# Laying out two filter matrices in DRAM with one contiguous run per partition and load

## What was changed

On the host, W1 and W2 (39 x 128 rows of 128 numbers) are transposed to 128 rows of 39 x 128 numbers, so that row g of the array is what partition g of SBUF receives. A load of 13 features of W1 was 1664 runs of 512 bytes and is 128 runs of 6656 bytes; the two loads of W2 (28 and 11 features) go from runs of 512 bytes to 128 runs of 14336 and of 5632 bytes. Bytes, destinations, queues, order and waits are as before.

```diff
-            w2v = w2.rearrange("(f g) m -> g f m", g=128)
...
             sp.wait_ge(l0_steps, L0T * NBLK)
-            sp.dma_start(w2early.rearrange("g (f m) -> g f m", m=M), w2v[:, 0:W2_EARLY, :]).then_inc(w2a_in, 16)
+            sp.dma_start(w2early, w2[:, 0:W2_EARLY * M]).then_inc(w2a_in, 16)
...
             sp.wait_ge(c1_ready, NBLK * TILES - 1)
-            sp.dma_start(w2late.rearrange("g (f m) -> g f m", m=M), w2v[:, W2_EARLY:F, :]).then_inc(w2b_in, 16)
+            sp.dma_start(w2late, w2[:, W2_EARLY * M:F * M]).then_inc(w2b_in, 16)
...
             third = F * M // 3
-            w1v = w1.rearrange("(f g) m -> g f m", g=128)
-            w1raw_v = w1raw.rearrange("g (f m) -> g f m", m=M)
             for k in range(2):
-                act.dma_start(w1raw_v[:, 13 * k:13 * k + 13, :], w1v[:, 13 * k:13 * k + 13, :]).then_inc(w1_in[k], 16)
+                act.dma_start(w1raw[:, third * k:third * k + third], w1[:, third * k:third * k + third]).then_inc(w1_in[k], 16)
...
-            act.dma_start(w1raw_v[:, 26:F, :], w1v[:, 26:F, :]).then_inc(w1_in[2], 16)
+            act.dma_start(w1raw[:, 2 * third:F * M], w1[:, 2 * third:F * M]).then_inc(w1_in[2], 16)
...
+    def by_row(w):
+        return np.ascontiguousarray(w.reshape(F, 128, M).transpose(1, 0, 2).reshape(128, F * M))
...
-        "w1": arr["L0_rec_f1"],
-        "w2": arr["L0_rec_f2"],
+        "w1": by_row(arr["L0_rec_f1"]),
+        "w2": by_row(arr["L0_rec_f2"]),
```

## The computation

```python
e = jnp.stack([tbl_0[ids[:, 0]], ..., tbl_38[ids[:, 38]]], axis=1)      # 512 x 39 x 16
x0 = xk = e
for W in (f0, f1, f2):       # (39*39, 128), (128*39, 128), (128*39, 128)
    z = jnp.einsum('bfd,bgd->bfgd', x0, xk).reshape(b, f * g, d)
    cur = jnp.einsum('bpd,pm->bmd', z, W)
    outs.append(cur); xk = cur
z = jnp.sum(jnp.concatenate(outs, axis=1), axis=-1)
h = jnp.concatenate([z, dense_ctx], axis=1)
h = jnp.maximum(h @ W_top1 + b_top1, 0.0)
h = jnp.maximum(h @ W_top2 + b_top2, 0.0)
y = h @ W_top3
```

## The kernel as it stood

| what | value |
|---|---|
| time, median of 3 (lowest to highest) | 654.61 us (653.37 to 654.81) |
| time of the profiled execution | 655.92 us |
| its span | 653.9 us |
| busy share PE, DVE, ACT, POOL | 95%, 83%, 83%, 75% |
| mean granted clock of TensorE | 0.995 |
| DMA share in the stretches 0 to 4, 4 to 8, 8 to 12, 16 to 20 us | 0.47, 1.05, 1.16, 0.16 |
| GB/s in the same stretches | 110, 283, 282, 12 |
| gathers of tiles 0 and 1 issued until | 10.43 us, 14.19 us |
| first low part of W1 on VectorE (line 665) | at 16.55 us, 1.89 us long |
| ids: issued, waited for until | 0.74 us, 5.8 us |
| second part of W2 on the queue of SyncE: issued, first read by ScalarE | 595.32 us, 614.83 us |
| first part of W2: issued, first read by GpSimd | 555.68 us, 568.38 us |

### Its profile

The page is one execution under the profiler, slowest core; times in us unless marked ns, Lnnn a source line. Parts: engine busy times, 40 slices in busy tenths (PEclk is TensorE's granted clock), DMA queues, the critical chain, the costliest instruction groups (busy, mean ns, idle before and its releaser), DMA issues.

```text
span 653.9 us, 12272 instructions
## 1 busy us (share of the span) xinstructions
PE 623.1 (95%) x2653; PEld 485.2 (74%) x2653; DVE 539.6 (83%) x1221; ACT 539.7 (83%) x1881; POOL 491.4 (75%) x459
## 2 busy tenths in 40 slices
PE   0788899999999999999999999999999999999998
PEld 0466578888888888888888888888888888875673
DVE  0668779989898989898989889898989898998870
ACT  1446588989898989898989989898989898987762
POOL 5887879889898979898989898898988754241430
PEclk9989989999999999999999999999999999999999
DMA  8336432322223131223132313223230320402000
GB/s 219 66 72 125 118 81 44 69 56 53 71 40 84 16 90 28 75 45 80 42 83 43 82 42 63 61 53 71 38 87 10 91 72 1 115 1 75 4 0 1
DMA packets 65502, 40.32 MB, mean 62 GB/s; under 512 B 37486, under 2 KB 50480, under 8 KB 65482
## 3 DMA queue, kind: packets, MB, share of 16 engines
q1 hardware_dynamic: 54201, 35.37, 22.9%
q0 software_dynamic: 5184, 1.29, 2.2%
q10 hardware_dynamic: 6097, 3.44, 2.1%
HBM read 38.13 MB, written 1.94 MB: 61 GB/s over the span
## 4 chain that ended last, share of the span: by engine, by line
PE 88%; issue 4%; DVE 3%; ACT 2%; SPq 2%; DMA 1%; ACTq 0%; DVEq 0%
PE psa L935 13%; PE psa L931 13%; PE psa L932 13%; PE psd L931 8%; PE psd L935 8%; PE psd L932 8%; PE psg L905 5%; PE ps L869 4%; PE ps L868 4%; PE ps L870 3%; PE psg L999 1%; PE psg L993 1%; DVE cur L603 1%; DVE parts L632 1%; ACT parts L754 1%
## 5 line engine op out<-in xcount | busy, mean ns | idle before, releaser
L754 ACT ACTIVATE parts<-psa,x0c 128x128 f32<-128x128 f32 x1536 | 449.2, 457 | 60.5 <-PE psa L935 48.5
L632 DVE SCALAR_TENSOR_TENSOR parts<-psd,x0c,parts 128x128 f32<-128x128 f32 x960 | 266.2, 344 | 56.5 <-PE psd L935 50.4
L603 DVE TENSOR_REDUCE cur<-parts 128x64 f32<-128x1536 f32 x128 | 223.7, 1749 | 6.5 <-DVE parts L632 2.5
L931 PE MATMUL psa<-w1h,x1h 128*128 128x512 f32 x384 | 169.0, 440 | 3.4 <-ACT parts L754 2.8
L424 POOL TENSOR_TENSOR z0l<-pairs,z0h 117x512 fp32r<-117x512 f32 (+1 forms) x98 | 127.0, 1304 | 43.8 <-ACT z0h L707 43.1
L935 PE MATMUL psa<-w1h,x1l 128*128 128x512 f32 x384 | 152.8, 398 | 2.6 <-issue 2.6
L932 PE MATMUL psa<-w1l,x1h 128*128 128x512 f32 x384 | 151.6, 395 | 0.0
L405 POOL DMA_INDIRECT emb<-tables,idx x130 | 126.5, 973 | 23.9 <-issue 23.8
L414 POOL TENSOR_TENSOR pairs<-x0t,pairs 117x512 f32<-117x512 f32 (+1 forms) x98 | 127.0, 1305 | 1.7 <-DMA x0t<-x_rows 1.1
L931 PE MATMUL psd<-w1h,x1h 128*128 128x512 f32 (+1 forms) x256 | 100.8, 394 | 1.1 <-DVE parts L632 1.1
L935 PE MATMUL psd<-w1h,x1l 128*128 128x512 f32 (+1 forms) x256 | 97.6, 381 | 0.0
(11 more groups left out here) (106 smaller groups left out, 569.9 us busy)
## 6 DMA issues: line engine op xcount, KB each, us to landing
pairs<-x_rows SPq DMA_DIRECT2D x105, 156.0 KB
pairs<-x_rows SPq DMA_DIRECT2D x30, 234.0 KB
x0t<-x_rows SPq DMA_DIRECT2D x45, 78.0 KB
gram<-w ACTq DMA_DIRECT2D x3, 832.0 KB, 7.8
emb<-tables,idx POOLq DMA_INDIRECT x130
pairs<-x_rows_first SPq DMA_DIRECT2D x8, 136.5 KB
x_rows<-emb SPq DMA_DIRECT2D x13, 72.0 KB
wt_sb<-w_top SPq DMA_DIRECT2D x1, 768.0 KB, 6.3
```

What stands on the lines that cost most here:

```text
L603: return dve.tensor_reduce(cur1[:, t % 2, first:end], terms[:, first:end, :, :], AX.XY, ALU.add)
L632: op = dve.scalar_tensor_tensor(acc, y[:, M * j:M * j + M], x0c[:, t, GF * g + j:GF * g + j + 1], acc, ALU.mult, ALU.add)
L754: op = act.activation(lanes(dst, j), y[:, M * j:M * j + M], ACT.Copy, scale=x0c[:, t, GF * g + j:GF * g + j + 1])
L931: pe.matmul(y[:, 0:n], hi, w1h[:, c], start=True, stop=False)
```

## Expected

The prediction took the start to be bound by a chain of transfers: ids, tile 0's gathers, write of its rows, load back. Gathers landing about 1.3 us earlier were summed as 654.6 - 1.2 = 653.4 us, range 651.9 to 655.2.

## Measured

New time over old: 0.9964, so close to no change.

| | before | after |
|---|---|---|
| time, median of 20 executions | 654.65 us | 652.04 us |
| lowest to highest | 652.84 to 656.36 us | 650.02 to 654.09 us |
| ratio, 95% interval | | 0.9964 (0.9953 to 0.9975) |
| span of the profiled execution | 653.9 us | 650.5 us |

A forecast was written before the change was run, and what follows sets the result against it.

The forecast's parts named there:

- the place: Start of the kernel: W1's 512-byte runs fill the DMA engines while tile 0's gathers land; W2 is off the path.
- the direction: Whole kernel: larger runs drain W1 sooner, so faster; chance 0.43 for faster by over 0.2%, 0.48 for within 0.2%.
- the handing on: Tiles 1 to 3 follow one another on SyncE's queue, so the shift passes on; TensorE, 95% busy afterwards, keeps it.
- which wait the drain lengthens: Tile 0, last gather's issue to row write: 5.03 us against 3.7 in a quieter stretch, so 1.3 us to gain.
- the cap by tile 1: VectorE's earlier low part of W1 slows tile 1's gathers, there at 19.2 us against 19.5 wanted; gain capped near 1.6 us.
- the sum: Whole kernel: 654.6 us less 1.2 us gives 653.4 us.
- the way to slower: Start: 6656-byte runs no faster, gather packets wait behind them, gathers land near 17 us; 656.1 us, chance of slower 0.09.

## Looking back

### Why the time fell, and what of the prediction held

**Main cause.** W1 (2.5 MB) is loaded at the start beside the chain that sets it: ids, gathers, write of tile 0's rows to DRAM, load back. In runs of 6656 bytes instead of 512 the DMA engines moved 382 GB/s instead of 282 from 8 to 12 us, and their busy share from 12 to 16 us fell from 0.97 to 0.29. The load back of tile 0's rows is issued once the rows have landed, behind W1's drain: at 18.48, 18.00 and 18.80 us in three profiles with 512-byte runs, at 16.61, 16.89 and 16.76 us in three with long ones, 1.7 us earlier on average. When VectorE has tile 2, the last transfer that it waits for in block 0, it is 2.5 us earlier (37.05, 37.63 and 38.85 us against 35.27, 35.61 and 35.27). With only W1 in the new layout the kernel took 651.57 us against 654.08 (ratio 0.9953), with only W2 in it 653.78 us (0.9988, interval across 1). That the drain matters and not the number of runs as such was shown with the old runs and the last third of W1 held back: the load back was issued at 16.76 us. (That third then ran beside the load back, VectorE had tile 2 at 38.70 us, and the time stayed at 653.67 us against 653.35.)

"DMA: Bandwidth & Descriptors" of the Trainium skill says, under "Queues, rings and completion order", that each DMA engine takes turns between the queues that have work for it. So the few small packets of the row writes share engines with W1's. The trace agrees: their landing took 1.1 to 1.5 us in the six profiles in which hardly any of W1 was then under way (1.35 us in the changed kernel), and 2.6 and 3.3 us beside full engines (only W2 in the new layout, and the old runs issued after the ids). The kernel before is one of the six: in its profile the ids were late, the rows were written from 15.46 us, just as W1 drained, and landed in 1.20 us.

**Right: the place, the direction and the handing on.** The prediction put the effect in the first 20 us, named W1's drain, left W2 out of it, and let the shift pass through SyncE's queue to tiles 1 to 3. All of that is measured: tile 1's write moved from 20.81 to 18.91 us. TensorE keeps the shift, as was said: from the last tile of block 1 to the last of block 15 (the 16th and the last of VectorE's 128 reductions into `cur`, two for each tile of samples) the eight profiles take 480.5 to 481.0 us, whatever the layout, so the gain arises ahead of them.

**Wrong: which wait the drain lengthens.** It was said that the gathers of tile 0 land 1.3 us sooner after their issue, 3.7 us instead of 5.03. They landed 13.46 - 8.67 = 4.8 us after it, only 0.2 us sooner, and with 512-byte runs in other executions 5.1 and 4.5 us after it. A landing of 3.6 us was seen only where a third of W1 was held back; with all of it under way, in long runs or short, it was never below 4.3 us. The write moved by 2.0 us in that pair mainly because the ids came 1.3 us earlier, and that is not shown to be the layout's doing: with 512-byte runs and ids as early (used at 4.35 us) the write began at 13.60 us, and the load back still waited until 18.00. The step that W1 holds up when the ids are early is the landing of the written rows, which the prediction did not price. That the direction came out all the same is in part luck.

**Wrong: the cap by tile 1.** VectorE's low part of W1, moved from 16.55 to 11.02 us, did stretch a gather of tile 1 to 2.20 us, as foreseen. But that gather ended at 13.70 us, not near 15.5, since GpSimd had started 1.3 us earlier, and SyncE wanted tile 1 only at 18.91. With the changed kernel's ScalarE held until 13.46 us, which moves that low part out of the way of tile 1's gathers, the kernel took 651.52 us against 654.08 (ratio 0.9954, the changed kernel's is 0.9964), so no cost of this term is seen.

**Too small: the sum.** 1.2 us was forecast (the 1.3 us of the gathers' landing, less 0.1 us that no row gives) and 2.6 us measured (654.65 to 652.04, interval of the gain 1.6 to 3.1 us); 653.4 us was the point, and the result lies 0.1 us inside the range of 651.9 to 655.2. The mis-sized term is the shift and the way it is handed on. At tile 0's load back it was 1.7 us, and it was not passed on unchanged but grew: 2.0 us at the load back of tile 2 (31.53, 31.68 and 32.58 us against 29.99, 30.24 and 29.69), 2.5 us where VectorE has that tile. This is of the size of the measured gain; why the shift grows is not shown.

The clock does not make up the difference, though the profiles suggest it: TensorE's granted clock over the first 100 us was 0.97 in the five profiles with a late tile 0 and 0.98 to 1.00 in the three with an early one. Over whole executions it was nearly the same, 0.9937 on average with W1 in long runs (35 executions) and 0.9934 with W1 in short ones (73), and among executions with the same clock the long runs were 1.7 to 2.1 us faster. One run stays in part unexplained: with the changed kernel's load back delayed by 1.0 us, to 17.79 (1.35 us where VectorE has tile 2, at 36.73), by four small writes put ahead of it, the time was 653.85 us, level with the kernel before (ratio 1.0013, 0.9999 to 1.0027). It lost more than that delay.

**Did not happen: the way to slower.** Long packets that hold back the gathers were priced at 656.1 us. The gathers landed in 4.8, 4.4 and 4.5 us beside runs of 6656 bytes (changed kernel, only W1 in the new layout, ScalarE held), against 5.0, 5.1 and 4.5 beside runs of 512 (kernel before, only W2 in the new layout, and the old runs issued after the ids): no delay is seen.

### What to carry to other kernels

A bulk load that nothing on the path waits for can still set the start of a kernel, through the small transfers of the chain that runs beside it. Ask when the engines drain and which step of the chain is then in flight, and look at more than one execution before a landing time is taken for a property of the kernel: here ids used at 4.35 us instead of 5.81 brought the step that counted only 0.5 us forward. The same holds for the clock of one profile: compare the clocks of all executions before a difference is put down to it. Moving the bulk load elsewhere gained nothing here, as it met the next step of the same chain; longer runs made the load itself shorter, and that is what paid.

### What the runs showed of the hardware

- Runs of 512 bytes did not fill the DMA engines' rate: 282 GB/s at a full share against 382 GB/s with runs of 6656 bytes.
- ScalarE was held up by the many runs in its queue: issuing the identity behind two thirds of W1 took 4.02 us before and 0.43 us after, and its first computation moved from 13.63 to 6.89 us, for no gain here.
- In the profiled execution of the kernel before, ScalarE stood for 2.95 us before line 754 at 55.93 us, though the matmul it is said to wait for had ended by 53 us. In the other seven profiles none of its waits between 46 and 62 us is longer than 2.2 us (longer ones, of up to 3.67 us, come between 40 and 43 us). That execution, at 655.92 us, was 2.4 us slower than the mean of the kernel before at the same granted clock of 0.995 (653.5 us), so its span is no measure of the gain. The stall's cause was not looked for.
